# A decoder layer on one core: a new order in PSUM bank 5, one transfer for the halves, folding spread over pair 0

### What does this kernel compute?

```python
# x, ctx: (64, 128, 256)
q = rope(heads(x @ W_q.T + b_q)); k = rope(heads(x @ W_k.T + b_k))   # 16 heads of 16
v = heads(x @ W_v.T + b_v)
probs = softmax((q @ k.T + causal_mask) / sqrt(16))
x = layernorm(x + (probs @ v) @ W_o.T + b_o)
# cross attention: scores  (x Wq_c.T + bq_c)(ctx Wk_s.T + bk_s).T  and
#                          (ctx Wq_s.T + bq_s)(x Wk_c.T + bk_c).T
c2s = softmax(scores1 / 16) @ V_sub;  s2c = softmax(scores2 / 16) @ V_char
g = sigmoid(concat(c2s, s2c) @ Wg.T + bg)
x = layernorm(x + g * c2s + (1 - g) * s2c)
xn = x / rms(x) * norm_weight
logits = xn @ router_weight.T + router_bias      # then top 512 tokens of each of 16 experts,
...                                              # two matmuls with gelu, scatter, last layernorm
```

### Which lines change?

Order of bank 5. The value projection of the second batch moves from unit 0 to the end of unit 1, behind the router's matmuls; the transposes of the normed rows then stand in the bank before it. The router's logits use the upper half of the bank (columns from `D` = 256), the values the lower half, so that both stay in the bank together. The transposed logits move from unit 2 to unit 4 (their copy to unit 5). Waits are rewritten to match.

Halves. One transfer stores the halves of a batch instead of four, in another layout in DRAM; the stack loads gather from it, and the order of heads in the weights' columns changes with it. 

Start. Folding is cut up over units 0 to 6 of pass 0, and so is the splitting of the later weights into halves. VectorE, not GpSimd, clears the two stacks.

```diff
 # body of TensorE
-                if isinstance(i, int) and i == 0:
+                if isinstance(i, int) and i == 1:
                     pe.wait_ge(w_ready, len(W_PARTS))
-                    fold_weights()
+                    pe.wait_ge(columns_ready, 2)
...
                     if s == 0:
-                        project_v(i, 1)
                         cross_scores(i - 2, 0)
                         cross_values(i - 2, 1, 0)
                         for j in range(G):
                             transpose_xn(i - 3, j)
                     if s == 1:
...
                         for j in range(G):
                             router(i - 3, j)
+                        project_v(i, 1)
                     if s == 2:
                         transpose_cross(i - 2, 0)
-                        router_T(i - 3)
...
                     if s == 4:
                         cross_weigh(i - 2, 1)
+                        router_T(i - 3)
                         project_v(i + 1, 0)
...
+                    if isinstance(i, int) and i == 0:
+                        fold_step(s)
 # fold_step: products in units 0 and 1, biases in units 4 and 5
+            def fold_step(s):
+                if s == 0:
+                    pe.wait_ge(wx_loaded, 16)
+                    fold_products(0)
+                if s == 1:
+                    fold_products(1)
+                if s == 4:
+                    pe.wait_ge(later_loaded, 16 * len(LATER_LOADS))
+                    pe.wait_ge(folded_ready, 1)
+                    fold_biases(0)
+                if s == 5:
+                    fold_biases(1)
+                if s == 6:
+                    pe.wait_ge(w_ready, FIRST_PARTS + 1)
 # project_v, j == 1
-                elif exists(g + 1):
-                    need(pe, qkb_ready, G * (g + 1) + 1)
                 else:
-                    need(pe, qkT_ready, G * (g + 1))
+                    need(pe, xnT_ready, G * (g - 2))
+                    if isinstance(g, int) and g < 3:
+                        need(pe, qkb_ready, G * (g + 1) + 1)
 # transpose_xn
-                if exists(g + 3):
-                    need(pe, v_ready, G * (g + 4))
+                if exists(g + 4):
+                    need(pe, qkb_ready, G * (g + 4) + 1)
 # router_T
+                if exists(g + 4):
+                    need(pe, qkb_ready, G * (g + 5))
 # body of VectorE
+                    if s == 2:
+                        v_out(i, 1)
+                        for j in range(G):
+                            router_maximum(i - 3, j)
...
                     if s == 0:
                         cross_maxima(i - 2, 0)
                         norm1_stats(i - 1, 0)
-                        v_out(i, 1)
                         values_out(i - 2, 1, 0)
                     if s == 1:
                         normalise_heads(i - 1, 1)
                         cross_maxima(i - 2, 1)
-                        for j in range(G):
-                            router_maximum(i - 3, j)
...
+            dve.memset(kstack[:].bitcast(F32), 0.0).then_inc(consts, 1)
+            dve.memset(qstack[:].bitcast(F32), 0.0).then_inc(consts, 1)
 # transfers of the halves
-                for h in range(ROWSETS):
-                    sp.dma_start(qk_dram[:, j, :, h, :], qkT[h * PAIR:(h + 1) * PAIR].rearrange("r a c t -> r (a c) t").bitcast(F32)).then_inc(halves_stored, 16)
-                need(sp, halves_stored, 16 * ROWSETS * (n + 1))
+                sp.dma_start(qk_dram[:, j].rearrange("p k n -> p (k n)"), qkT[:].rearrange("p a c t -> p (a c t)").bitcast(F32)).then_inc(halves_stored, 16)
...
-                    q = qk_dram[:, j, 2 * DC * a:2 * DC * a + DC]
-                    sp.dma_start(qstack[at:at + PAIR, j].bitcast(F32), q.rearrange("r c h t -> r (c h) t")).then_inc(stacked[j], 16)
+                    q = qk_dram[:, j, 2 * a].rearrange("(h r) n -> r h n", r=PAIR)
+                    sp.dma_start(qstack[at:at + PAIR, j].rearrange("r (h c) t -> r h (c t)", c=DC).bitcast(F32), q).then_inc(stacked[j], 16)
```

More of the change, by code:

```diff
@@ L310, in decoder_attention @@
         FIRST_FULL, LAST_FULL = 4, NG - 3
+        FOLDED = ((0, 1), (2, 3))
         FIRST_PASS, LAST_PASS = -2, NG + 2
@@ L360, in spread @@
                 need(sp, qkT_ready, n + 1)
-                for h in range(ROWSETS):
-                    sp.dma_start(qk_dram[:, j, :, h, :], qkT[h * PAIR:(h + 1) * PAIR].rearrange("r a c t -> r (a c) t").bitcast(F32)).then_inc(halves_stored, 16)
-                need(sp, halves_stored, 16 * ROWSETS * (n + 1))
+                sp.dma_start(qk_dram[:, j].rearrange("p k n -> p (k n)"), qkT[:].rearrange("p a c t -> p (a c t)").bitcast(F32)).then_inc(halves_stored, 16)
+                need(sp, halves_stored, 16 * (n + 1))
                 for part, (a, b) in enumerate(PASSES):
                     at = part * PAIR
-                    q = qk_dram[:, j, 2 * DC * a:2 * DC * a + DC]
-                    sp.dma_start(qstack[at:at + PAIR, j].bitcast(F32), q.rearrange("r c h t -> r (c h) t")).then_inc(stacked[j], 16)
+                    q = qk_dram[:, j, 2 * a].rearrange("(h r) n -> r h n", r=PAIR)
+                    sp.dma_start(qstack[at:at + PAIR, j].rearrange("r (h c) t -> r h (c t)", c=DC).bitcast(F32), q).then_inc(stacked[j], 16)
+                    k = qk_dram[:, j, 2 * b + 1].rearrange("(h x r) n -> x r h n", x=2, r=HD)
                     for x in range(2):
-                        rows = slice(x * HD, (x + 1) * HD)
-                        k = qk_dram[rows, j, 2 * DC * b + DC:2 * DC * (b + 1)]
-                        sp.dma_start(kstack[at + x * HD:at + (x + 1) * HD, j, x].bitcast(F32), k.rearrange("r c h t -> r (c h) t")).then_inc(stacked[j], 16)
+                        rows = slice(at + x * HD, at + (x + 1) * HD)
+                        sp.dma_start(kstack[rows, j, x].rearrange("r (h c) t -> r h (c t)", c=DC).bitcast(F32), k[x]).then_inc(stacked[j], 16)
             def body(i):
@@ L422, in _ @@
             pool.memset(v_aug[:, :, :, HD:HD + 1], 1.0).then_inc(consts, 1)
-            pool.memset(kstack[:].bitcast(F32), 0.0).then_inc(consts, 1)
-            pool.memset(qstack[:].bitcast(F32), 0.0).then_inc(consts, 1)
             pool.memset(wxv[:, :, :, :, D:VW].bitcast(F32), 0.0).then_inc(consts, 1)
             pool.memset(bxv[:, :, D:VW], 0.0).then_inc(consts, 1)
-            pool.wait_ge(first_loaded, 16 * len(FIRST_LOADS))
             def split_x(g, j):
@@ L536, in body @@
             def body(i):
+                if isinstance(i, int) and i == -1:
+                    pool.wait_ge(first_loaded, 16 * len(FIRST_LOADS))
                 if isinstance(i, int) and i == 0:
@@ L599, in transpose_qk @@
                     need(pe, v_ready, G * g)
-                    need(pe, lgT_ready, g - 3)
+                    need(pe, lg_step, G * (g - 3))
                 else:
@@ L688, in transpose_x1 @@
                     need(pe, v_ready, min(N // T, G * (g + 2)))
-                    need(pe, lgT_ready, g - 1)
+                need(pe, lgT_ready, g - 1)
                 last = None
@@ L694, in transpose_x1, with fold_products @@
                 last.then_inc(x1T_done, 1)
-            def fold_weights():
-                pe.wait_ge(wx_loaded, 16)
-                pe.wait_ge(later_loaded, 16 * len(LATER_LOADS))
+            def fold_products(s):
+                q, k = FOLDED[s]
                 last = None
[L701 to L705, removed]
-                last.then_inc(folded, 1)
[L707 to L715, removed]
-                    for c in range(DC):
-                        last = pe.matmul(bank[6][:, 8 + s:9 + s], bx[:, q, c:c + 1].to_broadcast([P, P]), bx[:, k, c:c + 1],
-                                         start=(c == 0), stop=(c == DC - 1))
-                last.then_inc(fold_columns, 1)
-                pe.wait_ge(columns_ready, 2)
@@ new lines, in fold_products, with fold_biases @@
+                for m in range(DC):
+                    for c in range(DC):
+                        last = pe.matmul(bank[6 + s][:, m * D:(m + 1) * D], wx_raw[:, q, c, m * P:(m + 1) * P], wx_raw[:, k, c, :],
+                                         start=(c == 0), stop=(c == DC - 1))
+                last.then_inc(folded, 1)
+            def fold_biases(s):
+                q, k = FOLDED[s]
+                last = None
+                for m in range(DC):
+                    for c in range(DC):
+                        pe.matmul(bank[6][:, s * DC + m:s * DC + m + 1], wx_raw[:, k, c, m * P:(m + 1) * P], bx[:, q, c:c + 1],
+                                  start=(c == 0), stop=(c == DC - 1))
+                    for c in range(DC):
+                        pe.matmul(bank[6][:, 4 + s * DC + m:4 + s * DC + m + 1], wx_raw[:, q, c, m * P:(m + 1) * P], bx[:, k, c:c + 1],
+                                  start=(c == 0), stop=(c == DC - 1))
+                for c in range(DC):
+                    last = pe.matmul(bank[6][:, 8 + s:9 + s], bx[:, q, c:c + 1].to_broadcast([P, P]), bx[:, k, c:c + 1],
```

(79 more changed lines are left out.)

### Where does the old version spend its time?

One profiled execution on the slowest core, in us unless ns is written; L12 is line 12 of the kernel. 1 busy time (PEld: TensorE's weight loads), 2 busy tenths in 40 slices (PEclk: granted clock), 3 DMA queues, 4 the chain that ended last, 5 costly groups with the idle time before them and its releaser, 6 DMA issues. The chain is left out here.

```text
span 1954.0 us, 41908 instructions
## 1 busy us (share of the span) xinstructions
PE 1598.0 (82%) x12466; PEld 1385.2 (71%) x12466; DVE 1414.9 (72%) x3489; ACT 945.4 (48%) x2607; POOL 1063.5 (54%) x1469
## 2 busy tenths in 40 slices
PE   5899999999999999989999999831148999999960
PEld 3687887888788788878877887731137888888850
DVE  2577787788777777877777877658866777778745
ACT  1555665665566566556656655510034333344416
POOL 4545655565555556555555654310017888888743
PEclk9899999999999999999999999975568999999985
DMA  5333433334343334333343433110024444554428
GB/s 159 104 108 91 109 107 102 96 112 111 87 109 110 105 89 118 107 92 107 106 112 89 114 103 94 34 46 0 0 61 128 131 129 115 133 133 111 130 25 341
DMA packets 176546, 203.24 MB, mean 104 GB/s; under 512 B 31008, under 2 KB 149664, under 8 KB 170736
## 3 DMA queue, kind: packets, MB, share of 16 engines
q1 hardware_dynamic: 160432, 176.90, 30.8%
q0 software_dynamic: 14336, 17.35, 5.2%
q10 hardware_dynamic: 1728, 8.39, 1.0%
HBM read 134.28 MB, written 68.26 MB: 104 GB/s over the span
## 5 line engine op out<-in xcount | busy, mean ns | idle before, releaser
L907 ACT ACTIVATE probs_a<-bank,nmax 128x128 f32<-128x128 f32 x1024 | 290.7, 375 | 5.5 <-DVE nmax L1135 5.3
L1135 DVE TENSOR_REDUCE nmax<-bank 128x4 f32<-128x512 f32 x256 | 175.2, 684 | 72.8 <-PE bank L623 72.2
L1882 PE MATMUL cbank<-xeT,w 128*128 128x512 f32 x768 | 196.3, 414 | 28.0 <-ACT h_full L1936 22.6
L1936 ACT ACTIVATE h_full<-cbank,b 128x512 f32<-128x512 f32 x128 | 88.3, 690 | 233.9 <-PE cbank L1882 180.6
L1882 PEld LDWEIGHTS cbank<-xeT,w 128*128 128x128 f32 x768 | 150.2, 199 | 69.2 <-ACT h_full L1936 28.5
L1899 PE MATMUL cbank<-w,h 128*128 128x256 f32 x1536 | 184.7, 280 | 0.6 <-DVE h L1980 0.6
L1899 PEld LDWEIGHTS cbank<-w,h 128*128 128x128 f32 x1536 | 181.5, 188 | 1.9 <-DVE h L1980 1.0
L638 PE MATMUL bank<-ident,probs_a 128*128 128x128 f32 x1024 | 157.0, 276 | 1.4 <-ACT probs_T L917 0.8
L623 PE MATMUL bank<-kstack,qstack 128*128 128x256 f32 x512 | 153.1, 381 | 0.0
L638 PEld LDWEIGHTS bank<-ident,probs_a 128*128 128x128 f32 x1024 | 124.2, 144 | 10.9 <-ACT probs_T L917 1.1
L1834 POOL DMA_INDIRECT x_rows<-y,scatter_rows x64 | 107.2, 1675 | 18.6 <-issue 18.6
(11 more groups left out here) (267 smaller groups left out, 4531.4 us busy)
## 6 DMA issues: line engine op xcount, KB each, us to landing
qk_halves<-qkT SPq DMA_DIRECT2D x256, 128.0 KB, 2.5
w_raw<-in_w SPq DMA_DIRECT2D x32, 1024.0 KB, 4.9
qstack<-qk_halves SPq DMA_DIRECT2D x192, 128.0 KB, 2.7
kstack<-qk_halves SPq DMA_DIRECT2D x384, 64.0 KB, 2.6
normed_rows<-row SPq DMA_DIRECT2D x64, 136.0 KB, 1.8
xT_raw<-in_xT SPq DMA_DIRECT2D x64, 128.0 KB, 2.4
xb<-in_x SPq DMA_DIRECT2D x32, 256.0 KB, 2.7
cT_raw<-in_cT SPq DMA_DIRECT2D x32, 256.0 KB, 3.0
```

Source lines behind the costliest of these rows:

```text
L907: last = act.activation(probs_a[:, t, h], bank[t % 2][:, h * T:(h + 1) * T], ACT.Exp, bias=nmax[:, UNITS * j + t, h:h + 1])
L1135: dve.tensor_reduce(out=nmax[:, UNITS * j + t], in_=bank[t % 2][:].rearrange("p (h k) -> p h k", h=HU), axis=AX_X, op=ALU.max, negate=True ...
L1882: last = pe.matmul(bank[m % 2][:], w1[:, k, a, c, m * P:(m + 1) * P], xeT[:, b, c, :], start=(s == 0 and c == 0), stop=(s == 2 and c == DC ...
L1936: act.activation(h_full[:, m % 2], bank[m % 2][:], ACT.Gelu, bias=b1[:, k, m:m + 1]).then_inc(gelu_ready, 1)
```

### How long did it take before?

| | |
|---|---|
| median of 3 runs | 1956.17 us (1954.54 to 1957.47) |
| the profiled execution: its time, its span | 1955.78 us, 1954.0 us |
| PE, DVE, ACT, POOL busy, share of the span | 82%, 72%, 48%, 54% |
| PE busy in 0 to 50 us, 50 to 100 us | 25.93 us, 42.13 us |
| PE busy in 422 to 800 us (378 us), 800 to 1210 us (410 us) | 351.96 us, 383.56 us |
| granted PE clock in 50 to 100 us, 422 to 1210 us | 0.87, 0.99 of full speed |
| DMA share in 422 to 1210 us | 0.38 |
| store of the halves, per transfer | 256 transfers, 128 KB, 2.5 us from issue to landing |
| loads of the stacks | 192 of 128 KB at 2.7 us, 384 of 64 KB at 2.6 us |

### Did it help?

Change in run time: -2.8%.

The changed kernel takes 1899.5 us (median of 4 runs, 1895.48 to 1905.25) against 1955.36 us for the kernel before (4 runs): a ratio of 0.9717, 95% interval 0.9703 to 0.973. It is faster by some 56 us.

What follows compares the result with a forecast made beforehand. The prediction took TensorE to bound the attention stage, idling mainly where one PSUM bank changes hands. It summed 43 + 8 = 51 us, less about 3 us for new waits, to 1908 us, range 1884 to 1936.

Steps and rivals of the forecast that it cites:

- Removed waits: TensorE's waits for VectorE's evictions: 1.9 us at the transposes of the normed rows and about 0.4 us at projections, gone each pair.
- A new wait of 0.8 us at the cross scores: Cross scores, now straight after the weighing (ends 601.75), wait for cross values VectorE writes until 602.53: about 0.8 us a pair.
- all unnamed waits: Deduction from the whole kernel's gain of 51 us for new waits: about 3 us.
- 1.9 + 0.4 - 0.8: Net gain per pair in the attention stage: two removed waits less the new cross-score wait, 1.5 us.
- the 43 us of the forecast: Attention stage gain: 1.5 us a pair over some 29 pairs, about 43 us.
- Folding and start, about 8 us: At the start, folding falls into pair 0, where TensorE idles about 8 of 50 us: 7 us, plus under 1 us.
- The first matmul: At the start, stacks cleared on VectorE finish the first split sooner, but it waits for value weights: under 1 us.
- The transfers, nothing in the steady stage: Transfers of halves are ahead of need in the steady stage and give nothing there.
- The way to a slower kernel: Stack loads in 1 KB pieces land too late for the scores, 2 us a pair, about 1970 us; slower: chance 0.05.

### Why was the prediction right, and where it was off?

The kernel became faster, by 56 us where 48 were forecast, and the time of 1899.5 us lies in the range of 1884 to 1936 us.

**Main cause.** Each of the loop's passes had TensorE standing 1.9 us at the transposes of the normed rows until VectorE had evicted the values from the bank they share; the change takes that dependence away. With only the old order put back into the changed kernel (the calls of TensorE, VectorE and ScalarE that go with bank 5), the wait of 1.9 us returned in every pass, the passes went from 36.7 to 38.2 us and the kernel from 1899.5 to 1943.4 us: 44 of the 56 us. The eviction was late because of what VectorE did before it, not because the bank was crowded. In the kernel before, with VectorE evicting the values ahead of the cross maxima and computing the router's probabilities one unit later, and nothing else changed, the passes took 36.4 us and the kernel 1902.5 us. The Trainium skill's page "PSUM — Partial Sum Buffer", section "Engine vs sequencer instructions", says of this that the queues of ScalarE, VectorE and GpSimd are strict FIFO. The trace of before agrees: the value projection started at 602.25 us and lasted 0.97 us, but its eviction started at 606.19 us, behind maxima and statistics:

```profile
602.25 0.97 PE L565 MATMUL bank<-wv,xT 128*128 128x256 f32 x6 [0.51 <-DVE qkb L1111]
...
604.15 0.42 DVE L1223 TENSOR_REDUCE xnmax<-bank 128x2 f32<-128x256 f32 x1 [0.43 <-PE bank L764]
...
605.51 0.43 DVE L1175 BATCH_NORM_STATS2 stats<-pre 128x6 f32<-128x256 f32 x1
...
606.19 0.42 DVE L1119 TENSOR_TENSOR v_aug<-bank,bqkv 128x256 f32<-128x256 f32 x1
```

**Removed waits, 1.9 us at the transposes and 0.4 us at the value projection in each pass: right.** Both are absent from the changed kernel's waits. A third, of 0.2 us at the transposes of the rotated heads, went too and was not in the forecast.

**A new wait of 0.8 us at the cross scores: mis-sized, 1.4 us measured.** The prediction took the moment at which VectorE had finished the cross values (602.53 us) as it stood, relative to a weighing of the attention values that ended at 601.75 us. But the rest of the pass moved as well. VectorE gets to the cross values by a chain (variance, GpSimd's roots, normed rows, eviction of queries and keys) that took 5.8 us from the variance in both kernels. TensorE ended the weighing 5.0 us after that variance before, and 4.4 us after it in the changed kernel: the 0.6 us that the forecast lacked. A second new wait, 0.3 us at the cross weighing, was not named. It alone took 8.5 us between 160 and 1160 us, where 3 us had been deducted for all unnamed waits.

**The clock: a term that was missing.** In five of 25 passes of the kernel before, the granted clock fell to half just behind the 1.9 us wait, and such a pass was 1.25 us longer (39.20 instead of 37.95 us): 6.3 us in all. The changed kernel shows 1.00 in all 25. With only VectorE's values evicted first, and with the router's probabilities moved too, the wait of 1.9 us was gone and the clock was 1.00 from 100 to 1190 us as well; with the old order put back into the changed kernel both the wait and five stretches at half clock returned. So removing this wait was worth more than its length. The Trainium skill's page "TensorE: Matmul & The Clock Gate", section "A second HAM failure mode: psum-queue depth-cycling", describes a kernel in which short idle times between groups of matmuls make the clock swing between its two levels. The trace of before agrees, with five swings in 25 passes. The wait's length alone does not decide it: it was 1.9 us in the other 20 passes too.

**Passes, 1.5 us each: the sum was right, its parts were not.** The measured 38.2 - 36.7 = 1.5 us matches the forecast of 1.9 + 0.4 - 0.8 by luck. (The 25 passes looked at gave 38.0 us; the 43 us of the forecast count 29.) The waits gave less, 2.7 us of TensorE's idle time in an undisturbed pass before (37.95 - 35.26) against 1.7 us after (36.64 - 34.91): 1.0 us. The clock gave 0.25 us. The rest, 0.3 us, is busy time of TensorE (35.26 against 34.91 us in passes at full clock); where it comes from is not shown.

**Folding and start, about 8 us: too low.** The loop's first mark came 12.5 us sooner in the changed kernel, and 10.2 us of it went away again when the old start was put back. The forecast counted only TensorE's idle time between 50 and 100 us as room for the folding. A wait inside the block, 2.0 us for the folded weights, went too. Up to the mark TensorE's idle time fell from 35.8 to 29.8 us; the other 6.5 us are busy time, and why it fell is not shown (19 of 1077 matmuls are missing from the changed kernel's trace there). The clock of the start varies between kernels: it was 0.88 in the first 100 us of the changed kernel, and 1.00 with the old order put back, where the mark came at 163.9 us instead of 168.3. The first matmul, forecast to gain less than 1 us, started at 10.16 us instead of 11.02, waiting for the value weights as expected.

**The transfers, nothing in the steady stage: right that they bring nothing.** With the old transfers put back the passes took 36.4 us, not more, and the kernel 1895.9 us. Whether the new transfers cost the 3.6 us between this and 1899.5 us stays open. The way to a slower kernel, stack loads that land too late, did not come: the loads took 0.2 us longer and no scores of the passes waited for them.

### What carries over to other kernels?

When an engine waits at a bank for an eviction, look at the evicting engine's list before rearranging the bank: what it does between the end of the matmuls and the eviction is the wait, and moving a call or two may be all that is needed (two calls of VectorE gave 1902.5 us here, the whole change 1899.5 us). A removed wait brings up the next one; to size that one, follow the chain that ends it back to an event that moves with the waiting engine, instead of reading its distance from the old trace. A call that moves in time can also become longer beside another engine's work, so read its length again after the move. Check the granted clock pass by pass: a wait of two microseconds that recurs may cost more than its length.

### What did the runs show of the hardware?

A wait of only 1.9 us, once a pass of 38 us, was followed by a granted clock at half (1.2 of 2.4 GHz) in five of 25 passes, and a pass with such a stretch took 39.20 us instead of 37.95. In the changed kernel, with one wait of 0.9 to 1.7 us and one of 0.3 us in each of 25 passes, it did not happen. One wait of 2.0 us there, at 1158.7 us, was not followed by it either.

VectorE's small operations are not of constant length. The scaling of 16 columns by a reciprocal (L1307) took 0.23 us in the median of the kernel before, between 300 and 1000 us, and 0.91 us in the kernel whose only edit was to evict the values first. There the longer ones ran beside operations of GpSimd and ended within 0.04 us of them in the pass looked at. That one causes the other is not tested. One of the short ones in the kernel before:

```profile
619.94 0.23 DVE L1307 TENSOR_SCALAR row<-lexp,lrec 128x16 f32<-128x16 f32 x1
```
